# Second attention of a vision tower: another order of the work on four engines

## What was changed

- The turned rows xT have two buffers. Image u+2's rows are normalised after exponentials 10, turned by TensorE in slot 12 and copied after exponentials 14; before they were turned in slot 17.
- Image u+1's values go from slots 8 and 9 to slots 15 and 17, behind heads 11 and 15. TensorE's `turn_maxima` of half 0 goes from slot 16 to 15, `turn_class_weights` from 15 to 14.
- VectorE's rounds of the two row tiles are done in turns: both `max`, then both `match_replace`, each with its own `top` and `rep`, and a wait for its own predecessor only. The closing chain of weights runs once over both tiles.
- GpSimd takes the class blocks and the base behind the shared context, the deviations of image u+2 ahead of the class values' blocks, and the two shares of weights together.
- The values' store to HBM is issued behind the shares' transfers. `vcb` has one buffer, `xnc` lies in a part of `eT`.

```diff
-    ROUNDS_AT = {0: 2, 2: 2, 3: 2, 4: 2, 5: 2, 6: 1, 7: 2, 8: 1}
+    ROUNDS_AT = {0: 1, 2: 1, 3: 1, 4: 1, 5: 1, 7: 1, 8: 1}
...
 # SyncE, body
                     sparse_class_values(u + 1, 1 - p)
-                    values_out(u + 1, 1 - p)
...
                 shares_in(u)
+                if more:
+                    values_out(u + 1, 1 - p)
...
 # GpSimd, body
                 if more:
-                    base(u + 1)
                     low_parts(u + 1, 1 - p)
-                    class_blocks(u + 1, 1 - p)
                 if not first:
                     shared_context(u - 1, 1 - p)
-                share_weights(u, 0)
+                if more:
+                    class_blocks(u + 1, 1 - p)
+                    base(u + 1)
+                if two:
+                    deviations(u + 2)
                 if more:
                     class_values(u + 1, 1 - p)
-                share_weights(u, 1)
-                if two:
-                    deviations(u + 2)
+                share_weights(u)
+                if more:
+                    low_maxima(u + 1, 0)
                 if three:
                     routed_rows(u + 3)
                 if more:
-                    low_maxima(u + 1, 0)
                     low_maxima(u + 1, 1)
...
 # ScalarE, body
                 probs(u, 10)
-                if more:
-                    values(u + 1, 1 - p, 0)
+                if two:
+                    rows(u + 2)
...
                 probs(u, 11)
-                if more:
-                    values(u + 1, 1 - p, 1)
...
                 probs(u, 14)
+                if two:
+                    turned_rows(u + 2, p)
                 probs(u, 15)
                 turned_weights(u)
                 take_quad(u, p, 3)
-                if two:
-                    rows(u + 2)
+                turned_class_weights(u)
                 if more:
                     sparse_probs(u + 1)
-                turned_class_weights(u)
-                if more:
                     turned_maxima(u + 1, 0)
-                if two:
-                    turned_rows(u + 2)
+                    values(u + 1, 1 - p, 0)
+                    values(u + 1, 1 - p, 1)
...
 # VectorE
-            def keep_round(s, r, src, dst, tp, rp):
-                dve.sem_inc(z["dve_go"], 1)
-                s(nc.vector.max(out=tp, in_=src if r == 0 else dst))
-                s.wait()
+            def keep_round(s, r, rows):
+
+                n = len(rows)
+                for src, dst, tp, rp in rows:
+                    if r:
+                        dve.wait_ge(s.sem, s.base + s.n - n + 1)
+                    dve.sem_inc(z["dve_go"], 1)
+                    s(nc.vector.max(out=tp, in_=src if r == 0 else dst))
...
-                    if sl in (8, 9) and more:
-                        values(u + 1, 1 - p, sl - 8)
...
+                            if j in (13, 15):
+                                values(u + 1, 1 - p, (j - 13) // 2)
...
 # TensorE, body
-                    if sl in (8, 9) and more:
-                        values(u + 1, sl - 8)
                     if sl == 11 and more:
                         turn_class_probs(u + 1)
+                    if sl == 12 and two:
+                        turn_rows(u + 2)
                     if sl == 13:
-                        turn_weights(u, more)
-                    if sl == 15:
+                        turn_weights(u, more, two)
+                    if sl == 14:
                         turn_class_weights(u)
-                    if sl == 16 and more:
-                        turn_maxima(u + 1, 0, True)
+                    if sl == 15 and more:
+                        turn_maxima(u + 1, 0)
...
+                    if sl in (15, 17) and more:
+                        values(u + 1, 1 - p, (sl - 15) // 2)
-                    if sl == 17 and two:
-                        turn_rows(u + 2)
```

More of the change, by code:

```diff
@@ L1586, in fused_attention @@
     vc8 = sb("fa_vc8", [BATCH, 2 * SEQ])
-    vcb = sb("fa_vcb", [NH, 2, SEQ])
+    vcb = sb("fa_vcb", [NH, SEQ])
     v2c = sb("fa_v2c", [P, 2, SEQ])
@@ L1596, in fused_attention @@
     eT = sb("fa_eT", [P, 8, 2 * SEQ])
+    xnc = eT[:, 7, 0:SEQ]
     e0T = sb("fa_e0T", [P, 2, TOK])
@@ L1609, in fused_attention @@
     sums2c = sb("fa_sums2c", [BATCH, 1])
-    top = sb("fa_top", [P, 8])
-    rep = sb("fa_rep", [P, 8])
+    top = sb("fa_top", [P, 2, 8])
+    rep = sb("fa_rep", [P, 2, 8])
     kept = sb("fa_kept", [P, 2])
@@ L1910, in shared_context, with share_weights @@
                 g.tensor_copy(ccT[:, :, ds(u, 1)], cx[:, p, :, SEQ:TOK]).then_inc(z["cc_ready"], 1)
[L1912 to L1916, removed]
+            def share_weights(u):
+                pool.wait_ge(z["wk_done"], u + 1)
+                for t in range(2):
+                    pool.sem_inc(z["pool_go"], 1)
+                    g.tensor_scalar(WK[:, t, 0:TOK], WK[:, t, 0:TOK], r2[:, t:t + 1], None, ALU.mult
+                                    ).then_inc(z["wk_ready"], 1)
             def low_maxima(u, k):
@@ L1975, in rows, with turned_rows @@
                 last.then_inc(z["xn_ready"], 1)
[L1977 removed]
+            def turned_rows(u, p):
                 act.wait_ge(z["x_ps"], u + 1)
[L1979 to L1980 removed]
+                cp(xT[:, p, :, 0:1], xTc[:, :, ds(u, 1)], ACT.Copy)
+                cp(xT[:, p, :, 1:TOK], ps[:, FB, :].rearrange("p (k t) -> p k t", k=KC), ACT.Copy).then_inc(z["x_taken"], 1)
             def queries(u, p):
@@ L2103, in body @@
                 probs(u, 10)
-                if more:
-                    values(u + 1, 1 - p, 0)
-                else:
+                if two:
+                    rows(u + 2)
+                if not more:
                     class_row_probs()
                 probs(u, 11)
-                if more:
-                    values(u + 1, 1 - p, 1)
                 probs(u, 12)
@@ L2134, in _ @@
             act.wait_ge(z["xct_sb"], 1)
-            turned_rows(0)
+            turned_rows(0, 0)
             act.wait_ge(z["w_ready"], 1)
@@ L2147, in _ @@
             turned_maxima(0, 0)
-            turned_rows(1)
+            turned_rows(1, 1)
             staged(act, body)
@@ L2273, in sparse_max @@
                                         ).then_inc(z["m2_ready"], 1)
-            def keep_round(s, r, src, dst, tp, rp):
-                dve.sem_inc(z["dve_go"], 1)
-                s(nc.vector.max(out=tp, in_=src if r == 0 else dst))
-                s.wait()
-                if r == ROUNDS - 1:
[L2280 to L2286, removed]
+            def keep_round(s, r, rows):
[5 more added lines that the diff above has]
+                    s(nc.vector.max(out=tp, in_=src if r == 0 else dst))
+                if r == ROUNDS - 1:
+                    for src, dst, tp, rp in rows:
+                        dve.wait_ge(s.sem, s.base + s.n - n + 1)
+                        dve.sem_inc(z["dve_go"], 1)
+                        s(nc.vector.tensor_copy(rp[:, 0:LAST], tp[:, 0:LAST]))
+                for src, dst, tp, rp in rows:
+                    dve.wait_ge(s.sem, s.base + s.n - n + 1)
+                    dve.sem_inc(z["dve_go"], 1)
+                    s(nc.vector.match_replace(out=dst, in_to_replace=rp if r == ROUNDS - 1 else tp,
+                                              in_values=src if r == 0 else dst, imm_value=-2.0))
             def kept_weights(s, src, dst, total, keptv, rv, om):
@@ L2299, in kept_weights, with keep @@
                 s.wait()
-            def keep(u, t, r):
-                if t == 0 and r == 0:
+            def keep(u, r):
+                if r == 0:
                     dve.wait_ge(z["e2_ready"], u + 1)
@@ L2305, in keep, with keep_weights @@
                         dve.wait_ge(z["wc_ps"], u)
[L2306 to L2310, removed]
+                keep_round(st, r, [(E2[:, t, :], WK[:, t, :], top[:, t, :], rep[:, t, :]) for t in range(2)])
+            def keep_weights(u):
+                st.wait()
+                kept_weights(st, E2[:, :, 0:TOK], WK[:, :, 0:TOK], sums2[:, :], kept[:, :], r2[:, :], sg[:, 1:2])
                 dve.sem_inc(z["wk_done"], 1)
@@ L2341, in class_row_weights @@
                 for r in range(ROUNDS):
-                    keep_round(s, r, E2c[:, :], WKc[:, :], top[B8, :], rep[B8, :])
+                    keep_round(s, r, [(E2c[:, :], WKc[:, :], top[B8, 0, :], rep[B8, 0, :])])
+                s.wait()
                 kept_weights(s, E2c[:, 0:TOK], WKc[:, 0:TOK], sums2c[:, 0:1], kept[B8, 0:1], r2c[:, 0:1], sg[B8, 1:2])
@@ L2355, in body @@
                 st.unit(u)
-                rounds = iter([(t, r) for t in range(2) for r in range(ROUNDS)])
+                rounds = iter(range(ROUNDS))
                 for sl in range(SLOTS):
@@ L2385, in body @@
                     for _ in range(ROUNDS_AT.get(sl, 0)):
-                        t, r = next(rounds)
-                        keep(u, t, r)
+                        r = next(rounds)
+                        keep(u, r)
```

(80 more changed lines are left out.)

17 lines of the change are left out of this document (8 added, 9 removed).

## The program it belongs to

```python
b, s, d = src.shape                      # 8, 257, 256
qkv = src @ in_proj_w.T + in_proj_b      # 16 heads of 16
scores = jnp.einsum('bhqd,bhkd->bhqk', q, k) / math.sqrt(dh)
ctx = jnp.einsum('bhqk,bhkd->bhqd', jax.nn.softmax(scores, axis=-1), v)
dense_output = ctx.transpose(0, 2, 1, 3).reshape(b, s, d) @ out_proj_w.T + out_proj_b
Q, K, V = src @ Qp_w.T + Qp_b, src @ Kp_w.T + Kp_b, src @ Vp_w.T + Vp_b
aw = jax.nn.softmax(jnp.einsum('bqr,bkr->bqk', Q, K) / math.sqrt(R), axis=-1)
kk = max(1, int(s * 0.2))                # 51
topv, topi = jax.lax.top_k(aw, kk)
sparse_attn = jnp.zeros_like(aw).at[bi, si, topi].set(topv)
sparse_attn = sparse_attn / (jnp.sum(sparse_attn, axis=-1, keepdims=True) + 1e-09)
fused = sig * dense_output + (1.0 - sig) * (sparse_attn @ V)
```

## Where the time went without the edit

| what | us |
|---|---|
| median of 3 runs | 1259.43 (1257.07 to 1259.88) |
| the profiled execution's own time | 1261.62 |
| its span | 1259.9 |
| TensorE matmul busy | 1020.1 (81%) |
| VectorE busy | 783.4 (62%) |
| ScalarE busy | 382.6 (30%) |
| GpSimd busy | 466.4 (37%) |
| mean granted TensorE clock | 0.912 |

### Profiler output for the unedited kernel

One profiled execution on the slowest core, in us unless ns is written; L12 is line 12 of the kernel. 1 busy time (PEld: TensorE's weight loads), 2 busy tenths in 40 slices (PEclk: granted clock), 3 DMA queues, 4 the chain that ended last, 5 costly groups with the idle time before them and its releaser, 6 DMA issues. The chain is left out here.

```text
span 1259.9 us, 21868 instructions
## 1 busy us (share of the span) xinstructions
PE 1020.1 (81%) x6656; PEld 745.2 (59%) x6656; DVE 783.4 (62%) x1865; ACT 382.6 (30%) x943; POOL 466.4 (37%) x576
## 2 busy tenths in 40 slices
PE   0167989799999974478988888988779997788887
PEld 0165777486777752245565565565469996565555
DVE  7974666554222227276776777767606785688885
ACT  0242333112222221043335244443224451322221
POOL 4972010154000006213323323221136774566665
PEclk9968999759999996688989998998789998799999
DMA  9903500033121111652662552562140000000000
GB/s 315 342 3 129 207 0 1 14 122 122 60 63 59 60 39 53 99 111 59 112 122 56 115 112 64 104 119 81 38 161 1 0 0 1 0 9 13 12 17 18
DMA packets 66590, 94.85 MB, mean 75 GB/s; under 512 B 9176, under 2 KB 58792, under 8 KB 65232
## 3 DMA queue, kind: packets, MB, share of 16 engines
q1 hardware_dynamic: 63312, 85.48, 25.6%
q0 software_dynamic: 3200, 8.43, 2.1%
HBM read 53.28 MB, written 40.34 MB: 74 GB/s over the span
## 5 line engine op out<-in xcount | busy, mean ns | idle before, releaser
L1505 PE MATMUL ex_ps<-we_raw,ex_xT 128*128 x320 | 117.6, 491 | 0.0
L2259 DVE TENSOR_REDUCE fa_nm<-fa_ps 128x2 f32<-128x514 f32 x128 | 83.6, 690 | 44.0 <-PE fa_ps L2501 43.5
L2048 ACT ACTIVATE fa_eT<-fa_ps 128x512 f32<-128x512 f32 x128 | 73.4, 590 | 64.9 <-PE fa_ps L2554 63.5
L3293 PE MATMUL qf_ps<-qf_wg,qf_xT 128*128 128x352 f32 x272 | 89.7, 481 | 2.1 <-ACT qf_xT L3134 1.4
L2501 PE MATMUL fa_ps<-fa_ks,fa_qs 126*128 126x258 f32 x256 | 62.3, 344 | 34.8 <-DMA fa_ks<-fa_qk_rows 15.7
L451 PE MATMUL tk_ps<-tk_u,tk_qb 64*32 64x64 f32 x1024 | 27.5, 295 | 67.6 <-POOLq L318 56.7
L1419 DVE COPY ex_hT<-ex_ps 128x384 f32<-128x384 f32 x40 | 22.3, 558 | 92.5 <-PE ex_ps L1514 92.4
L2554 PE MATMUL fa_ps<-fa_qs,fa_ks 128*128 128x256 f32 x256 | 68.0, 359 | 7.7 <-ACT fa_eT L2048 7.0
L3293 PEld LDWEIGHTS qf_ps<-qf_wg,qf_xT 128*128 128x128 f32 x272 | 50.8, 195 | 36.9 <-issue 6.9
L2501 PEld LDWEIGHTS fa_ps<-fa_ks,fa_qs 126*128 126x128 f32 x256 | 40.2, 203 | 54.6 <-issue 21.5
L2924 PE MATMUL ff_ps<-ff_xT,wg_f 128*128 128x128 f32 x544 | 66.1, 282 | 3.2 <-ACT ff_xT L2823 3.2
(11 more groups left out here) (493 smaller groups left out, 2390.9 us busy)
## 6 DMA issues: line engine op xcount, KB each, us to landing
x_rows<-tk_zero SPq DMA_DIRECT2D x8, 2176.0 KB, 17.7
we_raw<-in_L_ffn_W SPq DMA_DIRECT2D x24, 384.0 KB, 8.2
fa_qs<-fa_qk_rows SPq DMA_DIRECT2D x16, 514.0 KB, 8.1
fa_ks<-fa_qk_rows SPq DMA_DIRECT2D x32, 257.0 KB, 10.2
ex_xin<-x_rows SPq DMA_DIRECT2D x40, 128.0 KB, 2.0
y_rows<-ex_y SPq DMA_DIRECT2D x40, 128.0 KB, 1.7
fa_rsb<-fa_rs_rows SPq DMA_DIRECT2D x32, 132.0 KB, 2.7
fa_qk_rows<-fa_qhl SPq DMA_DIRECT2D x32, 128.5 KB
```

What stands on the lines that cost most here:

```text
L1505: last = mm(ps[:, bank + t % 2, 0:HD], xT[:, t % 2, k, :], raw[:, ds(e, 1), m, k * HD:(k + 1) * HD], start=(k == 0), stop=(k == KC - 1))
L2048: cp(eT[:, j % 8, :], ps[:, ST + j % 2, :], ACT.Exp).then_inc(z["e_ready"], 1)
L2259: nc.vector.tensor_reduce(nm[:, :, j], ps[:, b:b + 2, 0:TOK], AX.X, ALU.max, negate=True).then_inc(z["max_done"], 1)
L3293: last = mm(ps[:, GB + 2 * g + a, 0:HALF], xT[:, k, :], wg[:, g, k, a * HALF:(a + 1) * HALF], start=(k == 0), stop=(k == KC - 1))
```

## Measured

The kernel now needs 0.76% more time.

| | before | after |
|---|---|---|
| median | 1258.13 us (10 runs, 1255.63 to 1261.23) | 1268.04 us (10 runs, 1264.85 to 1272.10) |
| ratio, 95% interval | | 1.0076 (1.0060 to 1.0093) |
| span of the profiled execution | 1259.9 us | 1265.3 us (its own time: 1267.07 us) |
| TensorE, VectorE, ScalarE, GpSimd busy | 1020.1, 783.4, 382.6, 466.4 | 1015.1, 755.0, 382.5, 466.6 |
| mean granted TensorE clock | 0.912 | 0.908 |

The change made the kernel slower by 0.76%, about 10 us by the medians. The two profiled executions differ by 5.4 us, mostly because the one of before (1261.62 us) lies above its median. VectorE lost 28 us of work and the kernel got no faster.

A forecast was written before the change was run, and what follows sets the result against it. TensorE was taken to bound the eight images of the second attention. Gains of 11 us for seven images and 3 us for the last made 1259.4 - 14 = 1245 us, range 1235 to 1256.

The forecast's parts named there:

- TensorE bounds the stage, at work 41.19 of 45 us; what can be won is its idle time.: In the second attention's images TensorE is the bound, VectorE working 33.69 us; no product is removed, so only waits can go.
- About 15 us of waits go.: TensorE's waits for the values' hand-over (12.2 us) and the turned rows (2.7 us) go, 2.1 us an image.
- The heads start 2.5 us earlier.: With the values moved out of the half with VectorE's rounds, the heads can start about 2.5 us earlier in an image.
- About 4 us of values less the idle time there; net 1.6 us an image won, 11 us in all.: The maxima half must carry 4 us of values less its idle time; net gain 1.6 us an image, 11 for seven.
- The rounds in turns save VectorE 3.9 + 1.3 us an image.: VectorE's rounds lose the gap of a dependent pair, 14 x 0.28 = 3.9 us an image; one merged weights chain saves 1.3.
- 3 us won at the last image.: TensorE waits 3.87 us for the class row's rounds on VectorE; these begin about 3 us sooner, winning 3 us.
- The way to slower that was named: One shared bank handed over nine times in slots 11 to 17, values' last half exposed: 1264 us; slower had chance 0.09.
- 14 us for the hand-overs: Shared bank's round trips of TensorE and ScalarE: 0.4 us for five of them in seven images.
- The 1.96 us of exposed values: The values' last half stands bare at the image's end, costing 1.96 us more.

## Looking back

### Why the prediction was wrong

**The outcome and its cause.** The kernel got 10 us slower (1258.1 to 1268.0), because the next image's values were taken from a place where TensorE's work was nearly free and put into one where it costs its full length. With the values put back and everything else of the change kept, the kernel took 1248.3 us, 19.7 less; in the kernel before, moving the values alone cost 13 us (1271.7), about 7 of them a new queue for the shared bank. Everything else in the change is a gain of 10 us.

**Why the old place was free.** Between the start of the next image's projections and the first head of its plain scores lies a chain that is not TensorE's: the queries and keys are copied, split, written to HBM and read back. Before the change the last of its keys had landed 29.1 us after the start of the projections, on the mean of seven images, and the head started at 31.5. After it they landed at 29.0 and the head started at 29.2, in five of seven images within 0.1 us of the landing. So the 4 us of values that left this stretch could win 2.4 us at most, with the chain as long as it was.

Beside the chain ScalarE holds back two exponentials for the class probabilities. Leaving most of the values' product out, in the kernel with the values put back, saved nothing (1250.4 against 1248.3 us; the stretch 30.1 and 30.2 us). Moving ScalarE's class work away, with the values gone, took 10.8 us of waits for exponentials away and raised the waiting ahead of the first heads from 6.3 to 32.9 us (1272.0 us); there the head started within 0.1 us of the landing of its keys in all seven images. What holds the stretch thus changes with what is removed: the keys' trip, ScalarE's class work, or a lower clock.

**Why the new place is dear.** From the first head to the next projections TensorE's own work fills most of the time. With the values there this stretch took 18.5 us and TensorE was at work for 15.8 of them; with the values put back it took 15.0, 12.0 of them at work. Of two blocks of about 1.9 us, 3.5 us came through. The wait for the sparse probabilities in it, 1.44 us an image, was not filled, since the values come behind the head that waits: 10.1 us in total before and after.

**The steps, one by one.**

- *TensorE bounds the stage, at work 41.19 of 45 us; what can be won is its idle time.* This is the step that failed. The busy share was read as a bound over the whole image. In the stretch from the projections to the first head a good part of that work was filler in the shadow of the keys' trip and of ScalarE's class work. Taking the values out opened waits of 1.48 and 1.03 us an image, and compared with the kernel with the values put back the stretch is 0.9 us shorter; in the stretch behind the first head, where TensorE does bound, they cost 3.5 us.
- *About 15 us of waits go.* The named waits did go: the values' hand-over (12.2 us) is off the list and the turned rows' is 0.3 us where it was 2.7. But the waits for exponentials rose from 8.8 to 23.7 us, 14.9 more, and took all of it. Half of the hand-over's wait did not need the new place: with the rounds in turns alone it was 6.3 us.
- *The heads start 2.5 us earlier.* They start 2.3 us earlier after the projections (29.2 against 31.5), near the forecast, but not by its sum: 1.2 us of it are the projections, which ran at the full clock in six of seven images (3.95 us on the mean against 5.15), and with the values put back the heads start only 0.9 us later. The change of place gave 0.9 us.
- *About 4 us of values less the idle time there; net 1.6 us an image won, 11 us in all.* The half with the heads took 2.9 us more than before and 3.5 more than without the values. With the 2.3 us won ahead of it that is a loss of 0.6 us an image.
- *The rounds in turns save VectorE 3.9 + 1.3 us an image.* The rows give 0.93 us busy of 1.22, so 4.1 where the sum has 3.9. VectorE's busy time fell by 28 us. Alone the rounds in turns make the kernel 3.9 us faster (1254.6 us, ratio 0.9975). In the kernel after VectorE stands 41.0 us for the projection in the whole stage, where before it was under 1 us: what it was given back became mostly waiting.
- *3 us won at the last image.* The stretch from the seventh of the first heads to the end was 5.9 us longer. Its half with the heads is 3.4 us longer (17.9 against 14.4), and GpSimd's share of the context starts 3.2 us later (880.55 against 877.32), as its input waits for a reciprocal that VectorE now does behind the values (at 874.34, before at 870.57). TensorE and VectorE of the kernel after in the last image:

```profile
882.96 2.07 PE L2624 MATMUL fa_ps<-fa_v,fa_wT 128*128 128x256 f32 x4 [3.33 <-POOL fa_cx L1908]
892.08 0.69 DVE L2328 TENSOR_TENSOR z<-z,fa_ps 128x512 f32<-128x512 f32 x1 [9.85 <-PE fa_ps L2629]
910.42 0.38 PE L2635 MATMUL fa_ps<-ident,fa_got 8*128 8x8 f32 x2 [4.51 <-DVEq L2353]
```

  VectorE, early with its rounds, stands 9.85 us for the projection ahead of its last two rounds, and the class row's rounds end later than before; TensorE's wait for them grew from 3.87 to 4.51 us. With all rounds of the last image ahead of that sum the kernel took 1264.4 us, 3.6 less, though the two intervals overlap.
- *The way to slower that was named* was the shared bank handed over too often, with 1264 us. It was not that: the waits for it among the heads are under 1 us in total (0.5 and 0.2 us). The number came near the measured 1268 by luck, and its own terms do not give it: 14 us for the hand-overs and 1.96 once make 1261, and 1.96 in each of seven images makes 1273. The 1.96 us of exposed values in that sentence was right.

### What to carry to other kernels

A high busy share does not say that an engine's work bounds the stretch: before moving work out of a place, find what the next consumer waits for if that work is gone, and how much later than its landing the consumer starts. Here it was a trip through HBM that had begun with the projections, and 2.4 us were all that could be won. Work that stands in such a shadow should stay, and a stretch that TensorE's own work already fills is the wrong place for more. When a bundle of reorderings comes out slower, put back one move at a time: here one was worth 20 us on the wrong side and hid a gain of 10.

### What the runs showed of the hardware

TensorE's clock fell behind gaps, and taking work out made such gaps. In the kernel after, the projections ran at the full clock in the last six images (3.64 us for 16 passes), where before they took 5.35 us or more in five of seven. But behind the two waits that opened where the values had stood, the group's product of 16 passes took 1.81 to 1.91 us in six of seven images; with the values put back it took 1.05 us in all seven. One of the six, TensorE of the kernel after:

```profile
802.50 0.50 PE L2567 MATMUL fa_ps<-fa_qs,fa_ks 128*128 128x256 f32 x2 [1.48 <-ACT fa_eT L2051]
803.97 1.23 PE L2580 MATMUL fa_ps<-fa_e0T,fa_vblk 128*128 128x257 f32 x2 [0.96 <-ACT fa_eT L2051]
...
805.36 1.91 PE L2588 MATMUL fa_ps<-fa_eT,fa_v 128*32 128x256 f32 x16
```

In other images the same two products (L2580, L2588) took 0.60 and 1.05 us, at the full clock. The granted clock was 1.00 from 795 to 802 us and 0.50 from 804 to 808 us, the two levels 2.4 and 1.2 GHz. The Trainium skill, "TensorE: Matmul & The Clock Gate", Part 1, says that a gate sets TensorE's clock by how busy the engine has recently been, and only to these two levels; the trace agrees, with these 1.91 and 1.05 us. The unexpected part is the size: in the kernel with the values put back and most of their product left out, some 3 us of work an image, one image gave about 1.5 us of it back in these two products alone (1.21 + 1.91 against 0.60 + 1.05 us). On the mean of seven images the product of 16 passes took 1.63 us there, 0.6 more than with the full work.
